# Layer 0's causal attention: query tiles joined in pairs of equal width, and the output taken out of PSUM by VectorE and split on GpSimd

## What was changed

The 256 units become 136, each of exactly 2048 columns: tile 15 alone for its 16 heads, then tiles 14 and 0 together for each head, 13 and 1, and so on to 8 and 6, and last tile 7 with two heads in one unit. A unit is always two pieces of 1024 columns; where the second tile of a pair begins, row maximum and exponential are cut in two. All units have one lag. `O` and `Y` hold both sides of a pair. The output leaves PSUM by VectorE alone (reciprocal, then one multiplication into float32 in SBUF), which frees `O`; GpSimd makes the high and the low part from there. The output transpose is issued and its projection done once a unit. Queries are asked for 4 units at a time (4 heads of each side), with three buffers, and GpSimd's rotation comes in three parts over three steps, in one order with the splitting of outputs and the unpacking, a half of which comes every fourth step. Not shown below: the loads, the queries' matmuls (six for each head of a side, as before), and the helpers renumbered.

```diff
--- before.py
+++ after.py
...
+        LAG, LATER, LEAD = 3, 3, 7
...
-        qT = [[room[1][:, (2 * i + a) * N:(2 * i + a + 1) * N] for a in range(2)] for i in range(2)]
+        qT = [room[1][:, 3 * HALF * a:3 * HALF * (a + 1)].rearrange("p (s n) -> p s n", s=3) for a in range(2)]
...
+        out32 = sb("out32", [P, 2, 2 * DH])
...
-        O = ps("O", [P, CH])
-        Y = ps("Y", [P, CH])
...
+        GROUPS = [(NT - 1,)] + [(NT - 2 - g, g) for g in range(NT // 2 - 1)] + [(NT // 2 - 1, NT // 2 - 1)]
+        SHARED = len(GROUPS) - 1
+        LENGTH = [HEADS] * SHARED + [HEADS // 2]
+        FIRST = [HEADS * g for g in range(len(GROUPS) + 1)]
+        UNITS = [(g, j) for g in range(len(GROUPS)) for j in range(LENGTH[g])]
+        LAST = len(UNITS) - 1
+
+        def sides(u):
+
+            g, j = UNITS[u]
+            return [(t, 2 * j + e if g == SHARED else j) for e, t in enumerate(GROUPS[g])]
+
+        def segments(u, p):
+
+            out, at = [], 0
+            for e, (t, _) in enumerate(sides(u)):
+                a, b = max(at, HALF * p), min(at + P * (t + 1), HALF * (p + 1))
+                if a < b:
+                    out.append((e, a - at, b - at, a - HALF * p))
+                at += P * (t + 1)
+            return out
+
+        ASKS = [(g, r) for g in range(len(GROUPS)) for r in range(LENGTH[g] // 4)]
+        OF = {x: m for m, x in enumerate(ASKS)}
+
+        def first_unit(m):
+
+            return FIRST[ASKS[m][0]] + 4 * ASKS[m][1]
+
+        ASK = {max(0, first_unit(m) - LEAD): m for m in range(2, len(ASKS))}
+        FIELDS = {8 * b + 1 + 4 * a: (b, a) for b in range(NBLK) for a in range(2)}
+        STEPS = LAST + LAG + LATER + 1
+
+        def weighed(k):
+
+            return [k - LAG] if 0 <= k - LAG <= LAST else []
+
+        def projected(k):
+
+            return [k - LAG - LATER] if 0 <= k - LAG - LATER <= LAST else []
+
+        def finished(k):
+
+            return [UNITS[u][0] for u in projected(k) if UNITS[u][1] == LENGTH[UNITS[u][0]] - 1]
+
...
+            def turn_output(u):
+                w = 2 * len(sides(u))
+                if u >= 3:
+                    sp.wait_ge(s["y_step"], u - 2)
+                sp.wait_ge(s["o_split"], u + 1)
+                sp.dma_start_transpose(oT[:, u % 3, 0:w], orow[:, u % 2, 0:w * DH]).then_inc(s[f"ot_in{u % 3}"], 16)
+
...
+            for k in range(STEPS + 1):
                 if k - 1 in ASK:
-                    swap_queries(*ASK[k - 1])
-                for w in WEIGH.get(k - 1, []):
-                    if w % 2:
-                        turn_output(w // 2)
-                if 1 <= k <= len(UNITS):
-                    for p in range(len(pieces(k - 1))):
-                        turn(k - 1, p)
-                if k == 1:
-                    load_rope(1)
-                if k < len(UNITS) and UNITS[k][1] == 12 and UNITS[k][0] + 2 < NT:
-                    load_rope(UNITS[k][0] + 2)
-                if k < len(UNITS) and UNITS[k][1] == 4 and UNITS[k][0] > 0:
-                    load_block(UNITS[k][0])
-                for g in PROJECT.get(k - 1, []):
-                    if 2 * g % HEADS == HEADS - 2:
-                        store_tile(2 * g // HEADS)
-            store_tile(NT - 1)
+                    swap_queries(ASK[k - 1])
+                for u in weighed(k - 1):
+                    turn_output(u)
+                if 1 <= k <= LAST + 1:
+                    for p in range(2):
+                        turn(2 * (k - 1) + p)
+                for g in finished(k - 1):
+                    store_tiles(g)
+                if k % HEADS == 8 and k // HEADS + 1 < len(GROUPS):
+                    load_rope(k // HEADS + 1)
+                if k % 8 == 0 and 1 <= k // 8 < NBLK:
+                    load_block(k // 8)
...
+            def rotate(m, step):
+                g = ASKS[m][0]
+                w = len(GROUPS[g])
+                straight, crossed = (x[:, 0:CH * w] for x in (qraw, qswap))
+                high, low = (x[:, m % 3, 0:CH * w] for x in qT)
+                if step == 0:
+                    pool.wait_ge(s["rope_in"], TABLES[g])
+                    pool.wait_ge(s["qraw_in"], m + 1)
+                    pool.wait_ge(s["swap_in"], 2 * 16 * (m + 1))
+                    for x, y in ((straight, cos), (crossed, sin)):
+                        x4 = x.rearrange("p (e h n) -> p e h n", e=w, n=P)
+                        y4 = y[:, 0:w, :].rearrange("p e (a n) -> p e a n", a=1).broadcast_to([P, w, 4, P])
+                        own(pool.tensor_tensor(x4, x4, y4, ALU.mult))
+                    pool.sem_inc(s["rope_done"], 1)
+                elif step == 1:
+                    if m >= 3:
+                        pool.wait_ge(s["scores_done"], 2 * (first_unit(m - 3) + 4))
+                    own(pool.tensor_tensor(straight, straight, crossed, ALU.add))
+                    own(pool.tensor_copy(high, straight))
+                else:
+                    own(pool.tensor_tensor(low, straight, high, ALU.subtract))
                     pool.sem_inc(s["qraw_free"], 1)
+                    pool.sem_inc(s["q_ready"], 1)
...
+            def split_output(u):
+                w = DH * len(sides(u))
+                pool.wait_ge(s["o_free"], u + 1)
+                if u >= 2:
+                    pool.wait_ge(s[f"ot_in{(u - 2) % 3}"], 16 * ((u - 2) // 3 + 1))
+                high, low = (orow[:, u % 2, a * w:(a + 1) * w] for a in range(2))
+                own(pool.tensor_copy(high, out32[:, u % 2, 0:w]))
+                own(pool.tensor_tensor(low, out32[:, u % 2, 0:w], high, ALU.subtract))
+                pool.sem_inc(s["o_split"], 1)
+
...
+            for m in range(2):
+                for step in range(3):
+                    rotate(m, step)
+            for k in range(STEPS + 1):
+                for u in weighed(k - 1):
+                    split_output(u)
+                for step in range(3):
+                    if k - 2 - step in ASK:
+                        rotate(ASK[k - 2 - step], step)
+                if k - 1 in FIELDS:
+                    unpack(*FIELDS[k - 1])

...
+                for e, k0, k1, c0 in segments(u, p):
+                    q0 = CH * e + P * (j % 4)
+                    end = P * (sides(u)[e][0] + 1)
+                    c = c0
+                    while c < c0 + k1 - k0:
+                        c1 = min(c0 + k1 - k0, (c // CH + 1) * CH)
+                        ka, kb = k0 + c - c0, k0 + c1 - c0
+                        for i, (a, b) in enumerate(HALVES):
+                            ins = pe.matmul(S[n % NS][:, c:c1], qT[a][:, m % 3, q0:q0 + P], mem.kT[b][:, ka:kb],
+                                            start=(i == 0), stop=(i == len(HALVES) - 1 and kb < end))
+                        if kb == end:
+                            ins = pe.matmul(S[n % NS][:, c1 - P:c1], mem.ident_bf[:], mem.mask_bf[:], start=False, stop=True)
+                        c = c1
...
+            def project(u):
+                g, j = UNITS[u]
+                w = len(sides(u))
+                pe.wait_ge(s[f"ot_in{u % 3}"], 16 * (u // 3 + 1))
+                if j == 0 and g > 0:
+                    pe.wait_ge(s["y_free"], g)
+                for e, (t, h) in enumerate(sides(u)):
+                    for i, (a, b) in enumerate(HALVES):
+                        ins = pe.matmul(Y[:, 0 if g == SHARED else e, :], oT[:, u % 3, a * w + e, :], mem.wo[b][:, h, :],
+                                        start=(j == 0 and e == 0 and i == 0), stop=(h == HEADS - 1 and i == len(HALVES) - 1),
+                                        skip_group_check=True)
...
             for k in range(STEPS):
-                if k < len(UNITS):
-                    for p in range(len(pieces(k))):
+                if k <= LAST:
+                    for p in range(2):
                         scores(k, p)
                     if k in ASK:
-                        ask(*ASK[k])
-                for g in PROJECT.get(k, []):
-                    project(g)
-                for w in WEIGH.get(k, []):
-                    weigh(w)
+                        ask(ASK[k])
+                for u in projected(k):
+                    project(u)
+                for u in weighed(k):
+                    weigh(u)

...
+            def take_output(u):
+                w = len(sides(u))
                 v.wait_ge(s["o_done"], u + 1)
-                if u >= 4:
-                    v.wait_ge(s["o_high"], u - 3)
-                v.reciprocal(rinv[:, u % 4:u % 4 + 1], O[:, DH:OW]).then_inc(s["rinv_ready"], 1)
-
-            def rows_low(u, p):
-                n = NUMBER[u, p]
-                p0, p1 = pieces(u)[p]
-                w = p1 - p0
+                if u >= 2:
+                    v.wait_ge(s["o_split"], u - 1)
+                own(v.reciprocal(rinv[:, u % 2, 0:w].rearrange("p (e a) -> p e a", a=1), O[:, 0:w, DH:DH + 1]))
+                v.tensor_tensor(out32[:, u % 2, 0:w * DH].rearrange("p (e n) -> p e n", e=w), O[:, 0:w, 0:DH],
```

(196 more changed lines are left out.)

149 lines of the change are left out of this document (33 added, 116 removed).

## The computation

```python
    def _L0_attn_ref(x, gamma, Wq, Wkv, Wo):
        ...
        q = (xn @ Wq).reshape(b, n, h, dh).transpose(0, 2, 1, 3)
        kv = xn @ Wkv
        k, v = (kv[..., :dh], kv[..., dh:])
        ...
        q = q * cos + _rotate_half(q) * sin
        k = k * cos + _rotate_half(k) * sin
        q = q * scale
        sim = jnp.einsum('bhid,bjd->bhij', q, k)
        causal = jnp.triu(jnp.ones((n, n), dtype=bool), k=1)
        neg = -jnp.finfo(sim.dtype).max
        sim = jnp.where(causal, neg, sim)
        sim = sim - jax.lax.stop_gradient(jnp.max(sim, axis=-1, keepdims=True))
        attn = jax.nn.softmax(sim, axis=-1)
        out = jnp.einsum('bhij,bjd->bhid', attn, v)
        out = out.transpose(0, 2, 1, 3).reshape(b, n, h * dh)
        return out @ Wo
```

## Where the time went without the edit

| what | value |
|---|---|
| time, median of 3 runs (lowest to highest) | 2524.62 us (2517.54 to 2528.17) |
| the profiled execution: its time, its span | 2520.69 us, 2518.9 us |
| PE (TensorE matmul) busy | 1992.9 us (79%) |
| DVE (VectorE) busy | 1798.4 us (71%) |
| ACT (ScalarE) busy | 1234.2 us (49%) |
| POOL (GpSimd) busy | 908.3 us (36%) |
| mean granted TensorE clock, share of full | 0.927 |

### Profiler output for the unedited kernel

How to read it: one execution, slowest core, us unless ns; L and a number is a source line. 1 busy time by engine, 2 the same in 40 slices (tenths; PEclk the granted TensorE clock), 3 DMA queues, 4 the chain that set the end, 5 groups by cost and what they waited for, 6 DMA issues and landing times. The chain is left out here.

```text
span 2518.9 us, 44454 instructions
## 1 busy us (share of the span) xinstructions
PE 1992.9 (79%) x17023; PEld 1258.3 (50%) x17023; DVE 1798.4 (71%) x3212; ACT 1234.2 (49%) x1819; POOL 908.3 (36%) x768
## 2 busy tenths in 40 slices
PE   2579898888887788877756999965698999997777
PEld 1456676665665566665543555533233555542233
DVE  7478888787787777776655777749686655567783
ACT  1166676666665566554542443441144555454345
POOL 5352423433433435566542000052774000025651
PEclk9899999999999999998887999986599999998898
DMA  4189999999988789887647000011712644632331
GB/s 166 34 156 173 181 168 176 178 167 162 167 148 147 145 151 169 153 155 131 126 88 245 16 0 0 0 46 72 193 42 66 148 123 123 160 86 75 89 93 34
DMA packets 760352, 299.43 MB, mean 119 GB/s; under 512 B 689330, under 2 KB 744422, under 8 KB 758490
## 3 DMA queue, kind: packets, MB, share of 16 engines
q1 hardware_dynamic: 747866, 271.56, 53.7%
q0 software_dynamic: 12288, 25.21, 3.4%
HBM read 82.51 MB, written 46.33 MB: 51 GB/s over the span
## 5 line engine op out<-in xcount | busy, mean ns | idle before, releaser
L1541 DVE TENSOR_REDUCE s_pmax<-s_MX 128x1 f32<-128x512 f32 (+3 forms) x640 | 365.3, 606 | 182.9 <-PE s_MX L1322 87.7
L1471 ACT ACTIVATE s_PT<-s_ST 128x1024 f32<-128x1024 f32 (+3 forms) x320 | 278.8, 895 | 363.0 <-PE s_ST L1344 203.9
L675 ACT ACTIVATE a_probs<-a_S,a_negmax 128x1024 f32<-128x1024 f32 (+7 forms) x384 | 330.9, 865 | 213.6 <-DVE a_negmax L615 120.2
L553 PE MATMUL a_S<-k_part,acc 128*128 128x512 f16 (+3 forms) x1920 | 413.3, 359 | 21.3 <-POOLq L505 10.4
L628 DVE TENSOR_TENSOR a_rows<-a_probs,a_rows 128x1024 f16<-128x1024 f32 (+7 forms) x384 | 418.2, 1115 | 12.8 <-ACT a_rows L684 12.8
L571 PE MATMUL a_O<-v_part,x 128*128 128x129 f16 x4359 | 291.4, 226 | 137.9 <-DVE a_orow L635 119.1
L571 PEld LDWEIGHTS a_O<-v_part,x 128*128 128x128 f16 x4359 | 263.8, 101 | 172.7 <-DVE a_orow L635 157.8
L613 DVE TENSOR_REDUCE a_piecemax<-a_S 128x1 f32<-128x1024 f32 (+7 forms) x256 | 251.7, 983 | 118.3 <-PE a_S L553 116.5
L684 ACT CAST a_rows<-a_probs 128x1024 f16<-128x1024 f32 (+7 forms) x384 | 293.8, 790 | 52.6 <-DMA x<-a_rows 33.5
L1322 PE MATMUL s_MX<-s_ks,s_qs 102*128 102x512 bf16 (+3 forms) x640 | 227.9, 376 | 99.2 <-DVE s_pmax L1541 78.4
L498 POOL TENSOR_TENSOR a_qraw<-a_qraw,a_cos 128x512 f32<-128x512 f32 x64 | 89.1, 1392 | 601.6 <-DMA a_qswap<-a_qraw 569.6
(11 more groups left out here) (198 smaller groups left out, 3106.3 us busy)
## 6 DMA issues: line engine op xcount, KB each, us to landing
a_qswap<-a_qraw SPq DMA_DIRECT2D x64, 256.0 KB, 3.9
xe<-zeros SPq DMA_DIRECT2D x8, 1024.0 KB, 17.3
s_rows<-xe SPq DMA_DIRECT2D x32, 256.0 KB, 3.1
ye<-s_res SPq DMA_DIRECT2D x32, 256.0 KB, 2.2
s_qs<-qd SPq DMA_DIRECT2D x96, 64.0 KB
s_wg<-in_gate SPq DMA_DIRECT2D x32, 192.0 KB, 3.3
s_wu<-in_up SPq DMA_DIRECT2D x32, 192.0 KB, 3.8
s_wd<-in_down SPq DMA_DIRECT2D x32, 192.0 KB, 4.0
```

The lines of the kernel that those rows point to most:

```text
L553: ins = pe.matmul(S[n % NS][:, k0 - p0:k1 - p0], qT[i % 2][a][:, P * h:P * (h + 1)], mem.kT[b][:, k0:k1], start=(m == 0), stop=(m == len(H ...
L675: act.activation(probs[:, n % NP, 0:p1 - p0], S[USE["piece", (u, p)] % NS][:, 0:p1 - p0], ACT.Exp, bias=negmax[:, u % 4:u % 4 + 1]).then_i ...
L1471: act.activation(PT[:, u % 2, 2 * pr:2 * pr + 2, q0:CH], ST[pr][:, :, q0:CH], ACT.Exp).then_inc(s["exp_done"], 1)
L1541: ins = v.tensor_reduce(pmax[:, j % 2, hd, tt, r:r + 1], MX[n % 2][:, 0:w], AX.X, ALU.max)
```

## Measured

The edit saved 5.3% of the run time.

The changed kernel takes 2388.99 us (median of 4 runs, 2386.81 to 2396.6), beside 2525.77 us of the kernel before (median of 4). The ratio is 0.947, 95% interval 0.945 to 0.950: faster by 5.3%. The profiled execution took 2388.77 us, its span is 2387.0 us.

The account below looks back on a forecast made before the run. Steps were built from engine work, PE largest at 7.1 us, and put at 7.7 us: 136 x 7.7 = 1047, plus 35 for filling and draining, 1082 us, 146 us less: 2380 us, 8 times in 10 between 2315 and 2450.

Parts of the forecast that it names:

- Where the gain comes from: Attention of layer 0: 48 matmuls per 2048 columns took 6.9 us early, 13.5 us late; equal long steps save 146 us.
- The shorter way of the output out of PSUM: Attention of layer 0: the change takes a hop and ScalarE out of the output buffer's chain; no separate size given.
- The chain through the single output buffer: Late attention of layer 0: short steps wait for the one output buffer to come free, 13.5 us per 2048 columns.
- TensorE's work for each unit: Each new attention unit: six more query and three more projecting matmuls, 0.8 us; 113.7 / 18.2 + 0.9 = 7.1 us busy.
- GpSimd was put at about 6.2 us: Each new attention unit: rotations about 5 us, splitting outputs another 1.2 us; its contention lengthens rows_low.
- VectorE was put at 6.5 us: Each new attention unit: VectorE's work comes to about 6.5 us.
- The step of 7.7 us: Attention of layer 0: each of 136 equal steps takes 7.7 us, 1047 us together.
- one window of 126 us: Kernel before, 252 to 378 us: 874 matmuls, 18.2 full units at 6.9 us each, PE busy 114 us.
- the DMA share of 0.99: Kernel before, 252 to 378 us: the DMA queues' share, beside PE busy 114 and DVE 107 of 126 us.
- the 35 us set aside for filling and draining: Attention of layer 0: 35 us added to the 1047 us of steps, giving 1082 us.
- The way to the other side: GpSimd's late splits delay the next rows' transposes: steps of 9 us, 2555 us; slower by over 0.5% had chance 0.06.

## Afterwards

### Why the prediction was right

**The time.** 2380 us was predicted, with a range of 2315 to 2450, and 2389 us was measured.

**Where the gain comes from: right, and this is the main cause.** The prediction said that narrow query tiles, in short pipeline steps, pay far more for the same columns than full ones, and that equal units of 2048 columns spread the work evenly. Before, tiles 7 to 0 took 416.8 us for 36 units' worth of columns (11.58 us each) and tiles 14 to 8 took 7.81 us for each. The changed kernel takes 7.87 us for each, on average: 36 x 3.71 = 134 us saved, 5 us given back, 128 of the span's 132 us in that phase. Of the 128 us, 94 are idle time of TensorE that is gone (224 us before, 130 after), and 35 are shorter busy time for the same matmuls (849 and 815 us). With the pairs kept and the old output path put back the kernel took 2399 us (0.948 of before, interval 0.946 to 0.951), the same as the full change (0.947, 0.945 to 0.950). So the gain comes with the pairs and their even schedule (one lag, queries and unpacking in small even portions), which no run took apart.

**The shorter way of the output out of PSUM: without effect.** The prediction counted the hop taken from the chain in its favour, though not as a term of the sum. By itself, on the unequal units of before, the new path made the kernel 4.2% slower (2632 us). The whole loss lay in the narrow tiles (522 us in place of 417), where VectorE and the DMA queue waited for GpSimd's splits.

**The chain through the single output buffer as what held narrow steps: seen, not shown.** From 929 to 1346 us before, the waits were these (total us, times, longest):

```profile
PE a_O L571 <- DVE a_orow L635: 91.3, 59, 6.3
DVE a_orow L635 <- ACT a_orow L691: 89.9, 126, 7.1
```

TensorE waited 91 of 417 us for the output buffer here, 2.5 us for 2048 columns; in the wide tiles it was 81 of 656 us, 1.0 us for 2048 columns. From the first finished tile to the last this wait was 172 us before, 64 us with the change, and still only 94 us with the pairs and the old way out: pairing halves the number of outputs that go through the buffer. The surplus in the narrow tiles, 36 x 1.57 = 57 us, is an estimate of what the chain cost there beyond its cost in the wide tiles, well short of the 134. Halving the DMA transposes in the kernel before took 8 us from this stretch, so the queues were not the cause. But no run shortened that chain alone (a second output in the unused part of the buffer `O`, which is 512 columns wide and holds 129 of them, was not tried), and none held the clock, which was 0.89 in the narrow tiles and 0.95 with the change. So how much of the 134 us is the chain, how much the clock and how much the fixed parts of each step is open.

**TensorE's work for each unit: right.** 7.1 us were forecast (six more query matmuls, three more projecting ones, together 0.8 us by their rows, which the sum took as 0.9); 655.9 us busy for the 93 units that ran from 252 to 1008 us is 7.05 us. GpSimd was put at about 6.2 us and came to 495.6 / 93 = 5.3 us. VectorE was put at 6.5 us and came to 634.7 / 93 = 6.8 us.

**The step of 7.7 us: too small, and for a reason that the sum left out.** In the middle of the phase a step took 8.13 us. The prediction took one window of 126 us, in which a full unit ran in 6.9 us, as the pace before; all tiles from 14 to 8 averaged 7.81 us. It named the DMA share of 0.99 and then built the step from engine work alone. A paired unit also moves twice the queries and twice the output of a full unit of before, and the share is 1.00 over the phase. Two runs show this limit. Removing VectorE's 94 us of waits for a late weight load brought nothing (2395 us), as TensorE's waits for transposed rows rose from 43 to 91 us between 252 and 1008 us. Leaving out half of the row transposes as well brought 88 us (2307 us). 136 steps at 8.13 us would be 1106 us; from the first exponential to the last tile it was 1217.7 - 115.6 = 1102 us, where 1082 was forecast. The 58 us missing from the steps were made up in part by the 35 us set aside for filling and draining. These were not needed on top: the first 18 units took 136 us with the filling (7.6 us each) and the last 25 took 210 us with the draining (8.4 us each). Two errors of opposite sign left the phase 20 us off. That the total came within 9 us is in part luck: outside this phase the profiled kernel also became 7 us shorter, which the sum did not hold.

**The way to the other side: a real mechanism, but not here.** A late split that holds up the row transposes was said to lead to 2555 us. In the changed kernel, with GpSimd busy 66% from 252 to 1008 us, the queue waited for its splits 5 us in two waits in all. With the new output path on the unequal units of before it did, 162 us in 41 waits, and that kernel was slower than the one before.

**A rule that fits.** The Trainium skill, Perfetto Trace Analysis, section "Optimization Strategy", says that where a kernel has several regimes with different most-contended engines, interleaving them may help. The traces agree: before, up to 1008 us the tiles ran with a DMA share of 0.81 to 1.04 and, from there on, the narrow ones at 0.45 to 0.87, and joining them gave 5.3%.

### What to carry to other kernels

Where a pipeline's steps shrink (causal tiles, tails), divide the elapsed time by the work done in each stretch, not by the steps: here that showed 11.6 us against 7.8 us for the same columns, and pairing large with small brought all of them to 7.9 us. When a stretch already runs its queue at a share of 1.0, take that stretch's own time as the floor of the new step, plus what the new step moves more, before adding up engine work. A large wait in such a stretch is no promise of time: take the wait away, and look for where it comes back.

### What the runs showed of the hardware

- One and the same subtraction on VectorE (128 x 1024, both inputs in SBUF) takes from 1209 to 3387 ns. Its mean was 1392 ns in the kernel before (120 to 400 us, GpSimd busy 36% from 252 to 378 us). From 252 to 1008 us it was 1715 ns with the change (GpSimd busy 66%) and 2117 ns with half of the transposes left out (68%). The row maximum of 1024 columns, read from PSUM, stays near 1217 ns (1216 before, 1218 after). The Trainium skill, SBUF — State Buffer, section "Who interferes with whom", says that a VectorE instruction with two SBUF inputs contends with a GpSimd instruction that reads SBUF; the durations agree, though no run here took GpSimd's work away by itself. That GpSimd's busy time does not rank the means alone (with the old output path put back in the pairs it is busy 50% and the mean is 1752 ns) suggests that which instructions meet matters too.
- At a DMA share of 1.00 (173 GB/s from 252 to 1008 us of the changed kernel), a late load held VectorE up to 11.5 us; at 0.65 (113 to 117 GB/s), with half of the row transposes left out, the same late load held it 2.5 us at most between 252 and 1008 us. From issue to landing it took 2.7 us (median) in both, so the difference lies ahead of the issue, in the wait for its turn in the queue.
